# Splitting queries and keys into three bf16 parts on ACT and DVE instead of DVE and POOL, with new instruction sequences

**Profile.** The page is one execution under the profiler, slowest core; times in us unless marked ns, Lnnn a source line. Parts: engine busy times, 40 slices in busy tenths (PEclk is TensorE's granted clock), DMA queues, the critical chain, the costliest instruction groups (busy, mean ns, idle before and its releaser), DMA issues.

```text
span 432.0 us, 7631 instructions
## 1 busy us (share of the span) xinstructions
PE 385.4 (89%) x2804; PEld 277.0 (64%) x2804; DVE 277.1 (64%) x644; ACT 198.1 (46%) x325; POOL 119.6 (28%) x142
## 2 busy tenths in 40 slices
PE   7888888697999899978679899989887999999995
PEld 3675766464566665655326567855555788878884
DVE  2688588839666885775463556694826468545865
ACT  3471355355655588437265573116545512532210
POOL 1854236421324435145130272110017002000100
PEclk9998996998899999999899998989999899999999
DMA  8920411400006400458306476263004800000000
GB/s 282 417 114 12 99 24 49 99 2 1 2 0 137 71 14 27 89 123 157 36 3 148 75 156 90 49 117 58 4 1 93 129 0 3 4 25 2 0 26 24
DMA packets 21172, 29.80 MB, mean 69 GB/s; under 512 B 2768, under 2 KB 18448, under 8 KB 19472
## 3 DMA queue, kind: packets, MB, share of 16 engines
q1 hardware_dynamic: 21136, 29.31, 30.1%
HBM read 21.86 MB, written 7.34 MB: 68 GB/s over the span
## 4 chain that ended last, share of the span: by engine, by line
PE 68%; DVE 12%; ACT 7%; issue 5%; DMA 3%; POOL 2%; SPq 1%; POOLq 0%; DVEq 0%; ACTq 0%
PE pair L848 10%; PE outs L681 6%; PE pair L864 5%; PE pair L524 4%; PE pair L565 3%; PE pair L662 3%; PE pair L599 3%; PE last_bank L848 2%; DVE conv L1174 2%; ACT probs L993 2%; DVE fmx L1365 2%; PE pair L588 2%; PE pair L752 2%; PE pair L646 2%; PE pair L779 2%
## 5 line engine op out<-in xcount | busy, mean ns | idle before, releaser
L993 ACT ACTIVATE probs<-pair 128x1024 f32<-128x1024 f32 x64 | 64.0, 1025 | 36.2 <-PE pair L662 26.0
L848 PE MATMUL pair<-rows,w_experts 128*128 128x256 f32 x208 | 51.0, 393 | 0.0
L848 PEld LDWEIGHTS pair<-rows,w_experts 128*128 128x128 f32 x208 | 39.9, 195 | 6.7 <-issue 0.6
L524 PE MATMUL pair<-rows,w_w_in 128*128 128x256 f32 x152 | 38.4, 412 | 0.0
L681 PE MATMUL outs<-probs,xvals 128*32 128x256 f32 x512 | 36.7, 407 | 0.7 <-ACT probs L993 0.7
L524 PEld LDWEIGHTS pair<-rows,w_w_in 128*128 128x128 f32 x152 | 31.0, 208 | 5.8 <-issue 1.0
L1174 DVE SCALAR_TENSOR_TENSOR conv<-pair,w_mixer,conv 128x255 f32<-128x255 f32 (+2 forms) x72 | 30.7, 475 | 5.1 <-ACT conv L928 4.1
L1365 DVE TENSOR_REDUCE fmx<-pair 128x4 f32<-128x1024 f32 (+1 forms) x24 | 28.2, 1218 | 7.7 <-PE pair L756 7.7
L1013 ACT ACTIVATE probs<-pair 128x768 f32<-128x768 f32 x32 | 25.1, 810 | 14.8 <-PE pair L783 7.5
L1027 ACT ACTIVATE sg<-pair 128x256 f32<-128x256 f32 x26 | 10.0, 383 | 47.7 <-PE pair L848 47.7
L662 PE MATMUL pair<-stack_xq,stack_xk 48*128 48x256 bf16 x256 | 22.7, 280 | 9.7 <-issue 2.7
(11 more groups left out here) (269 smaller groups left out, 822.9 us busy)
## 6 DMA issues: line engine op xcount, KB each, us to landing
w_experts<-pack_experts SPq DMA_DIRECT2D x1, 3072.0 KB, 14.9
stack_fk<-scratch_fk SPq DMA_DIRECT2D x24, 128.0 KB, 4.4
stack_fq<-scratch_fq SPq DMA_DIRECT2D x24, 128.0 KB, 5.5
scratch_xk<-parts_xk SPq DMA_DIRECT2D x12, 128.0 KB, 4.9
stack_xk<-scratch_xk SPq DMA_DIRECT2D x8, 192.0 KB
scratch_xq<-parts_xq SPq DMA_DIRECT2D x12, 128.0 KB, 2.0
stack_xq<-scratch_xq SPq DMA_DIRECT2D x8, 192.0 KB
scratch_fk<-parts_xk SPq DMA_DIRECT2D x12, 128.0 KB, 1.9
```

The lines of the kernel that those rows point to most:

```text
L524: last = mm(work(step, b, i)[:, f * SEQ:(f + 1) * SEQ], w_in[:, k, first + f * P:first + (f + 1) * P], xnT[b][:, k, :], start=k == 0, stop ...
L848: last = mm(work(f"e{e}", b, 0)[:, g * SEQ:(g + 1) * SEQ], gate_up[:, e, k, g, :], hT[b][:, k, :], start=k == 0, stop=k == KD - 1)
L993: run(probs(f"x{n}", b, i)[:, :, :].rearrange("p a n -> p (a n)"), pair(f"x{n}", b, i)[:, :], ACT.Exp, scale=float(XD) ** -0.5).then_inc(s ...
```

**Starting point.**

| what | value |
|---|---|
| three runs | 427.19, 435.38, 437.69 us |
| median | 435.38 us |
| profiled execution: time, span | 433.79 us, 432.0 us |
| mean granted TensorE clock | 0.96 |
| TensorE matmul busy | 385.4 us (89%) |
| DVE busy | 277.1 us (64%) |
| ACT busy | 198.1 us (46%) |
| POOL busy | 119.6 us (28%) |
| chain that ended last | PE 68%, DVE 12%, ACT 7%, issue 5%, DMA 3%, POOL 2% |

**Reference program.**

```python
x = x + mixer(layernorm(x))                       # conv, chunked state-space sum, gated norm, W_out
x = x + cross_attention(layernorm(x), ctx)        # q, k = rmsnorm per head; softmax(q k^T / sqrt(8)) v
h = y + causal_attention(rmsnorm(y), ...)         # y = layernorm(x); softmax(mask(q k^T / 4)) v @ o_w
x = x + h + moe(rmsnorm(h), ...)                  # shared + sum of top-2 of 7, silu(x wg) * (x wu) / 8 @ wd
```

**Patch.** ACT rounds the first part, from `full` (it waits for the finished `full`, and for the parts tile to be free). DVE then subtracts, rounds the second part and subtracts again, in one step. POOL takes no differences any more. The decay inputs of the second half of the tokens are made by POOL at step `xbt` instead of `s0b`, ahead of the product with D. All five sequences and all bank choices are new. The semaphore `..._diffs`, which counted two per split, becomes `..._last_part`, which counts one.

```diff
 ORDERS = {
     "PE": (
-        "0000000aabaaaa0000010211100320200230303b00b1110c0000101111b1110011101101122210000222222021210122"
+        "00000a010a0aaaa000b011200100300232020b1030b031010bc001011111110110110110122210200012222221220121"
...
     "POOL": (
-        "aaabbbcccddd0000000000000011111111222222220033333333a0000aa00000001111110b0000000000000bb1111111"
+        "000aa0a00aaabb00bbbb01cccd0dcdcd0001d10c12d11220130213200020200023303303113111010100110001101010"
...
-    "full_k": {"xk_p": [("xk_diffs", 2, 1)], "pa": [("fk_diffs", 2, 1)]},
+    "full_k": {"xk_p": [("xk_last_part", 1, 0)], "pa": [("fk_last_part", 1, 0)]},
...
@@ SyncE
-                sync.wait_ge(s[f"{kind}_diffs"], 2 * b + 2)
+                sync.wait_ge(s[f"{kind}_last_part"], b + 1)
                 part_out(kind, b, 2, f"{kind}_last")
...
@@ ACT
+            def split_hi(kind, b):
+                act.wait_ge(s[f"{kind}_full"], b + 1)
+                if kind[0] == "f":
+                    act.wait_ge(s["plain"], 2 * b + (1 if kind == "fk" else 2))
+                after_last_user(act, SHARED_AT["parts_" + kind[1]], f"{kind}_f", b)
+                run(parts[kind][:, 0, :, :], full[kind][:, :].rearrange("p (f n) -> p f n", f=2), ACT.Copy)\
+                    .then_inc(s[f"{kind}_rounded"], 1)
...
@@ DVE
-            def split_hi(kind, b):
-
-                after_last_user(dve, SHARED_AT["parts_" + kind[1]], f"{kind}_f", b)
-                vec.tensor_copy(parts[kind][:, 0, :, :], full[kind][:, :].rearrange("p (f n) -> p f n", f=2))\
-                    .then_inc(s[f"{kind}_rounded"], 1)
-
-            def split_mid(kind, b):
-                dve.wait_ge(s[f"{kind}_diffs"], 2 * b + 1)
-                vec.tensor_copy(parts[kind][:, 1, :, :], full[kind][:, :].rearrange("p (f n) -> p f n", f=2))\
-                    .then_inc(s[f"{kind}_rounded"], 1)
+            def split_rest(kind, b):
+
+                f3 = full[kind][:, :].rearrange("p (f n) -> p f n", f=2)
+                dve.wait_ge(s[f"{kind}_rounded"], 2 * b + 1)
+                then(vec.tensor_tensor(f3, f3, parts[kind][:, 0, :, :], ALU.subtract))
+                vec.tensor_copy(parts[kind][:, 1, :, :], f3).then_inc(s[f"{kind}_rounded"], 1)
+                dve.wait_ge(s[f"{kind}_rounded"], 2 * b + 2)
+                vec.tensor_tensor(parts[kind][:, 2, :, :], f3, parts[kind][:, 1, :, :], ALU.subtract)\
+                    .then_inc(s[f"{kind}_last_part"], 1)
...
@@ POOL
-            def difference(kind, b, i):
-
-                pool.wait_ge(s[f"{kind}_rounded"], 2 * b + i + 1)
-                f3 = full[kind][:, :].rearrange("p (f n) -> p f n", f=2)
-                gp.tensor_tensor(f3 if i == 0 else parts[kind][:, 2, :, :], f3, parts[kind][:, i, :, :],
-                                 ALU.subtract).then_inc(s[f"{kind}_diffs"], 1)
...
-            steps = {"cs": lambda b: decays(0, b), "s0a": skip, "s0b": lambda b: decays(1, b),
+            steps = {"cs": lambda b: decays(0, b), "xbt": lambda b: decays(1, b), "s0a": skip,
...
-                     **{f"{kind}_f": lambda b, kind=kind: difference(kind, b, 0) for kind in KIND},
-                     **{f"{kind}_m": lambda b, kind=kind: difference(kind, b, 1) for kind in KIND}, "ra": router}
+                     "ra": router}
```

More of the change, by code:

```diff
@@ L80 @@
     "PE": (
-        "0000000aabaaaa0000010211100320200230303b00b1110c0000101111b1110011101101122210000222222021210122"
-        "2120c1b2c0bc0212330032d12212123132333131031001310133231cc33103032023d31121303213203000002d020d22"
-        "2123020dd002220021000310130213020020120000002001101111230113303232233222313212113311311331311332"
-        "1232121111232122123123323331213311212332133223323323232322233233233333333333"
+        "00000a010a0aaaa000b011200100300232020b1030b031010bc001011111110110110110122210200012222221220121"
@@ L85 @@
+        "22c00b22c1b10023233dc221212c21133303310330131001331131000230c331302d322d31312132d313002000020021"
+        "d2202d202310020000230111102220223233000130000000021001111031232323132232123132311113311131310212"
+        "1233331211221121221233332233313111323113222323323323232232323233323333333333"
     ),
     "ACT": (
-        "00112233000000aabaaaa0000100100020003203b000bbbb1111c0000011111111101110101112222000022222200122"
-        "212221110ccccc2000002223333d12121222113333331010113330000000000000133311111333322d3231223332dddd"
@@ L89 @@
-        "222212222200000200111111111111100300300232222222222222000000000000033333333333311111113113333333"
-        "3333333111122212211122122112222111111233322332332332233223322223333333333333"
+        "00000a10102a320a001a300b0001a0a002023000b0b1b00113c0bb100011111111101011101221201020012222222022"
+        "11201c0222c0c023c002c230d123132121133133312303131301213030003111013030000301200d232d3213232d3221"
+        "22d02201001d011110122021103211032022221300123203220020200022200003033303331133311111131331313333"
@@ L91 @@
+        "3131333333222122120112112212221112133312232332132323332223322323333332333333"
     ),
     "DVE": (
[L93 to L96, removed]
+        "00000aaba000b1cbc00da210c00d012100300302da0a302000b100131011001b11111111111110221020211100222022"
@@ L97 @@
+        "22222001200120c0b202213110223233c2201331313333121002311330300120233c132303313d113223000200002302"
+        "0d23110323d2202311201201010002222000023010000002300100111310132232132232321123111231312113313110"
+        "1313332212112121221332332333122312111332331332232323222332332323233333333333"
     ),
     "POOL": (
-        "aaabbbcccddd0000000000000011111111222222220033333333a0000aa00000001111110b0000000000000bb1111111"
-        "11111122222222222211111111111111c220000cc2222233333322222222222222330333303030033333000000000000"
@@ L101 @@
-        "00000000111133333333333333ddd1222211111111111111111111111100000000000000022222222222222222222222"
-        "2233333333111111111111111333333333333333333333222222222222222333333333333333"
+        "000aa0a00aaabb00bbbb01cccd0dcdcd0001d10c12d11220130213200020200023303303113111010100110001101010"
+        "001001102202222212122212212111111112111122203222223220220323333103323222030003200000003000300033"
+        "301300000203131013331133333333232212311111111211122210111111111122222222220222022000022303033200"
@@ L103 @@
+        "0023031111223333133333333333313122123333233211011113122322232222333333333333"
     ),
     "SP": (
[L105 to L108, removed]
+        "000000000000000000010001000101101111111111011111111122121221221222222222222222222322233333333333"
@@ L109 @@
+        "33333a3a3aa3a3a333333b3bcbbccc0bdd0b1d0d0000000001011000c002111111110201211211202211222202000002"
+        "00020022c200020200003000d0000300011111101232000103233032333311133313233313222221d221111221333111"
+        "1111112121111111212222223022222222322333323323332323331333333233333333333333"
     ),
@@ L158 @@
 SHARED = {
-    "full_k": {"xk_p": [("xk_diffs", 2, 1)], "pa": [("fk_diffs", 2, 1)]},
-    "full_q": {"xq_p": [("xq_diffs", 2, 1)], "pb": [("fq_diffs", 2, 1)]},
+    "full_k": {"xk_p": [("xk_last_part", 1, 0)], "pa": [("fk_last_part", 1, 0)]},
+    "full_q": {"xq_p": [("xq_last_part", 1, 0)], "pb": [("fq_last_part", 1, 0)]},
     "parts_k": {"xk_f": [("xk_last", 16, 15, "xk_to_dram", 32, 31)],
@@ L1095, in _ @@
                      **{f"f{n}": lambda b, n=n: causal_step(b, n) for n in range(5)},
+                     **{f"{kind}_f": lambda b, kind=kind: split_hi(kind, b) for kind in KIND},
                      "l1c": l1c, "l2c": l2c, "l3c": l3c, "l4a": l4a, "l4c": l4c, "ctx": ctx, "opa": oproj_a,
@@ L1273, in heads_f @@
                     .then_inc(s[f"{kind}_full"], 1)
-                dve.wait_ge(s[f"{kind}_full"], b + 1)
-                split_hi(kind, b)
             def xv(b):
@@ L1349, in proj_b @@
                     .then_inc(s["fv"], 1)
[L1351 to L1354, removed]
             def f_max(b, n):
@@ L1477, in _ @@
                      "xv": xv, "xk_f": lambda b: heads_f("xk", b), "xq_f": lambda b: heads_f("xq", b),
-                     "fk_f": lambda b: f_split("fk", b), "fq_f": lambda b: f_split("fq", b),
-                     **{f"{kind}_m": lambda b, kind=kind: split_mid(kind, b) for kind in KIND},
+                     **{f"{kind}_m": lambda b, kind=kind: split_rest(kind, b) for kind in KIND},
                      **{f"xb{n}": lambda b, n=n: x_back(b, n) for n in range(3)}, "pa": proj_a, "pb": proj_b,
```

**Predicted.** TensorE was taken as the bound, busy 385.4 of 432.0 us, with only 46.6 us idle to win. From 435.4 us, net 3.2 us from the split and 4 us, less a little, from new sequences gave 429 us, range 420 to 438.

**After the run.** Run time went up by 2.0%.

With the change the kernel takes 438.97 us, the median of four runs (436.92 to 441.99). The kernel before, in the same comparison, takes 434.03 us (four runs, 427.19 to 437.69). The ratio is 1.0195 with a 95% interval of 1.0124 to 1.0266: the change made the kernel about 2% slower, and 438.97 us lies just above the predicted range.

The account below looks back on a forecast made before the run.

Parts of the forecast that it names:

- 5.8 us of relief at two waits of TensorE: Causal maxima wait 3.1 us for the keys' stack, a cross-attention score 2.7 us; a shorter split puts both within reach.
- a price of 2.6 us for load on DVE and ACT: A ninth of 23.9 us added load (DVE net 13.8, ACT 10.1) reaches TensorE, as its idle share of the span.
- a credit of some 4 us from the new sequences: New sequences move TensorE's other 40.8 us of idle time and by judgement take off a tenth, 4 us, less a little.
- DVE was to get 13.8 us more: Sixteen splits give DVE 21.8 us and take 8.0 away, net 13.8 on 277.1 us.
- 10.1 were expected: ACT's added load from rounding the first part in the splits: 10.1 us over 198.1 us.
- the predicted net of this part: Split's relief at the two stack waits, 5.8 us, less 2.6 us for load on DVE and ACT: net 3.2 us.
- The strongest way to the other side: DVE's subtractions delay TensorE by all 13.8 us, the DMA still sets both waits: 449 us; slower by over 2%: 0.14.

**Why the prediction was wrong: the new sequences cost TensorE 14 us of idle time.**

The prediction was 429 us, between 420 and 438. It counted on 5.8 us of relief at two waits of TensorE for the stacks of queries and keys, on a price of 2.6 us for load on DVE and ACT, and on a credit of some 4 us from the new sequences. Measured were 438.97 us against 434.03 us, a ratio of 1.0195 (1.0124 to 1.0266).

**The main cause of the loss is the new instruction sequences with their bank choices, not the split.** With the old sequences and banks and the new split the kernel took 1.0035 times the time before (0.9953 to 1.0116), with the new sequences and banks and the old split 1.0274 times (1.0162 to 1.0385), and with the new sequences and hardly any split work still 1.0138 times (1.0038 to 1.0237). The new sequences include the earlier place of POOL's decay inputs. No run puts the new banks on the old sequences, so the shares of the two are not told apart. The profiled executions, with TensorE's idle time as the span less its busy time, and the part of it in which it waited for the earlier reader of a PSUM bank:

| kernel | ratio to before | span | TensorE busy | idle | of it bank waits | clock |
|---|---|---|---|---|---|---|
| before | | 432.0 | 385.4 | 46.6 | 8.7 | 0.960 |
| old sequences, new split | 1.0035 | 430.4 | 383.7 | 46.7 | 9.7 | 0.968 |
| after | 1.0195 | 435.1 | 374.3 | 60.8 | 22.7 | 0.991 |
| new sequences, old split | 1.0274 | 444.0 | 382.1 | 61.9 | 23.2 | 0.976 |
| new sequences, hardly any split work | 1.0138 | 438.3 | 382.2 | 56.1 | about 22 | 0.973 |
| new sequences, other banks | 1.0183 | 435.5 | 384.5 | 51.0 | 12.7 | 0.968 |
| new sequences, other steps placed anew | 1.0298 | 440.7 | 382.9 | 57.8 | 23.7 | 0.970 |
| new sequences, both | 1.0106 | 433.0 | 380.0 | 53.0 | 12.4 | 0.980 |

**The step that failed** is the one that had no row: that the new sequences would take a tenth, 4 us, off the other idle time, "by judgement". In the kernel after, TensorE's idle time is 14.2 us longer instead. Bank waits grew by 14.0 us (22.7 − 8.7), waits for operands by 2.5 us, and the rest of the idle time shrank by 2.3 us. In a bank wait TensorE has its operands but must not write yet, as ACT or DVE has not read the bank out. The cross-attention scores, for example, waited 7.0 us in six places for ACT's exponentials, where they had waited 1.9 us in four. In one of these places ACT first squared the keys of a batch and loaded a table. On the whole, though, the exponentials did not come later: from the end of the matmuls to the start of their exponential it took 0.97 us before and 1.04 us after in the median, and 55.8 and 49.5 us summed over the 64 of them. So a later ACT alone does not account for these waits; which bank TensorE takes next counts too. "Perfetto Trace Analysis" of the Trainium skill, section "Matmuls", says that independent matmul groups should rotate through different PSUM banks, so that ACT or DVE can empty one while the next group runs; the trace agrees, since other banks alone took the bank waits from 22.7 to 12.7 us.

**What the bank waits explain of the time.** Other banks took 9.8 us of TensorE's idle time away, but the median only went from a ratio of 1.0195 to 1.0183, for the clock that was granted in those runs was lower (0.964 to 0.978, against 0.972 to 0.991). Other banks together with another order on ACT, DVE and POOL gave 1.0106, by the ratios about half of the loss back; another order without other banks gave nothing, 1.0298. At like clocks, 0.976 to 0.985, the kernel before took 426.2 us, the kernel after 439.6 us (one run), the one with other banks 434.3 us (one run), the one with other banks and another order 433.2 to 434.8 us: some 5 to 6 of 13 us came back. So the bank waits are shown as what the added idle time consists of, and as a part of the loss at like clock, under half by these few runs. The rest, some 7 to 8 us there, is open: TensorE's own order of steps was not varied.

**The relief of the two waits came in part.** Of the 5.8 us that were called within reach, 3.9 us came: the wait of the causal maxima for the stack of keys went from 3.1 to 1.9 us, the other, 2.7 us at a cross-attention score, is gone. The chain now runs through DVE's subtraction and rounding of the queries, SyncE's issues and a stack DMA of 7.25 us, where it had run through a POOL difference and 6.51 us of the same DMA. This relief cannot be put down to the shorter split alone: with the new sequences and the old split 1.1 us was left of the two waits, so the new order moved them too. That the wait of 2.7 us was one for a stack is a reading: no trace names its releaser.

**The relief was the term that was too large; the price of the load is not refuted.** DVE was to get 13.8 us more; it got 5.3 us (277.1 to 282.4), though its part of the splits grew by 15.0 us (19.0 to 34.0). Its other work became shorter, while POOL's busy time fell from 119.6 to 82.4 us. One place shows how the two hang together. In the kernel before, DVE wrote two halves of normalised rows while POOL took a difference:

```profile
34.76 1.57 DVE L1132 TENSOR_SCALAR rows<-x,mv,rstd 128x256 f32<-128x256 f32 x2
34.93 1.25 POOL L1589 TENSOR_TENSOR full_xk<-full_xk,parts_xk 128x512 f32<-128x512 f32 x1 [0.52 <-DVE parts_xk L1262]
```

In the kernel after, the same two at another place, with POOL idle, take less than half of that:

```profile
201.20 0.73 DVE L1141 TENSOR_SCALAR rows<-x,mv,rstd 128x256 f32<-128x256 f32 x2
```

ACT got 9.4 us, where 10.1 were expected. The split alone, with the old sequences, moved the time by 0.35%, or 1.5 us, with an interval from 2.0 us faster to 5.0 us slower; the predicted net of this part, 3.2 us faster, lies outside it. In its trace the 3.1 us wait for the stack of keys is gone, the other of 2.7 us still there, and TensorE's idle time the same as before (46.7 against 46.6 us): what the one wait gave, some 3 us, came back in other waits. If that is put down to the load, it is near the 2.6 us that the prediction set down as the price; no run shows it apart. The relief, 5.8 us in the prediction, was 3.1 us there, the term that was too large. In the new sequences, leaving out nearly all work of the split took 4.7 us off TensorE's idle time and moved the time little (439.86 against 438.97 us, ratios 1.0138 and 1.0195 with intervals that overlap).

**The strongest way to the other side was the wrong rival.** It had the loss come from DVE's load, with 449 us. Taking away nearly all work of the split left a ratio of 1.0138. The time did end on the slower side, but for a reason that was not priced: five new sequences and all banks were treated as a small credit.

**What to carry to other kernels.**

A change that comes with new sequences and buffer choices is two changes: price the arithmetic and the order apart, and without a row for the order, give it no credit but a range to both sides. In a list of TensorE's waits, look for releasers that make no operand of the waiting matmul: those are most likely banks that have not been read out, and the choice of banks and the reader's queue are where to look. Compare TensorE's idle time and its busy time separately, since a change of the granted clock can hide 10 us of new idle time in the span.

**What the runs showed of the hardware.**

**The granted clock did not follow the idle time.** The kernel with 60.8 us of idle time was granted 0.991, the one with 46.6 us 0.960, and four runs of the kernel after had 0.972 to 0.991 where the kernel before had 0.946 to 0.979 in its runs. Nor does more idle time always raise it: with the new sequences and the old split it was 0.976 at 61.9 us, with another order on ACT, DVE and POOL 0.970 at 57.8 us. The sum of the matmuls' times follows the clock: 385.4 us at 0.960, 382.2 at 0.973, 374.3 at 0.991. In the kernel after the clock fell from 2.4 to 1.2 GHz once inside, at 65.5 us, in a wait of TensorE of 1.4 us that followed one of 2.3 us, while waits of 1.5 us at other places brought no fall. In the kernel before it fell eight times, in or soon behind waits of 0.7 to 3.1 us. The page "TensorE: Matmul & The Clock Gate" of the Trainium skill, section "A second HAM failure mode: psum-queue depth-cycling", tells of a kernel in which frequent small pauses between bank groups make the clock swing between its two levels. The two traces don't agree with it, and the measurement decides: the kernel after, with 22.7 us of bank waits, swung less than the kernel before with 8.7 us. Another kernel with 23.7 us of them, the one with the other steps placed anew, was granted 0.970. What makes the difference stays open.

**DVE is slowed beside POOL.** DVE's second rounding took 427 ns in the median and 2003 ns at most, its last subtraction 693 and 2266 ns. The long ones stand beside POOL's product of two 128x1024 tiles: at 154.66 us the rounding takes 2003 ns and at 156.70 us the subtraction 2266 ns, while POOL runs two of these products from 154.10 to 158.42 us. "GPSIMD Engine Reference" of the Trainium skill, section "Specifications", says that POOL's interface to SBUF is shared with VectorE and that they contend where DVE's instruction runs in a mode with two ports or has two SBUF inputs. The trace agrees for the subtraction, which has two inputs, and shows the slowing for the rounding too, which has one; whether the rounding ran in a mode with two ports no run shows.
